# Three half tiles of the gated product made by ScalarE and GpSimd in place of VectorE, and all calls in another order

**Trace summary.** One profiled execution on the slowest core, in us unless ns is written; L12 is line 12 of the kernel. 1 busy time (PEld: TensorE's weight loads), 2 busy tenths in 40 slices (PEclk: granted clock), 3 DMA queues, 4 the chain that ended last, 5 costly groups with the idle time before them and its releaser, 6 DMA issues.

```text
span 84.4 us, 2742 instructions
## 1 busy us (share of the span) xinstructions
PE 77.3 (92%) x1035; PEld 56.4 (67%) x1035; DVE 66.8 (79%) x160; ACT 57.1 (68%) x101; POOL 47.2 (56%) x117
## 2 busy tenths in 40 slices
PE   5999999999999999999999998999968899998840
PEld 2367748798889878788787787575535565765530
DVE  3564986996847988997799993589999999999740
ACT  0615376999879984234079978947469999985630
POOL 5650488789992006379584846303887309668030
PEclk9999999999999999999999999999999999999997
DMA  1876899970000049400000297600000000110233
GB/s 15 235 241 238 190 378 353 380 309 25 0 8 0 4 82 83 91 0 12 0 0 8 59 189 143 113 0 0 0 0 0 0 0 0 62 41 29 66 124 124
DMA packets 11748, 7.60 MB, mean 90 GB/s; under 512 B 6552, under 2 KB 11480, under 8 KB 11736
## 3 DMA queue, kind: packets, MB, share of 16 engines
q1 hardware_dynamic: 11068, 6.93, 31.5%
q10 hardware_dynamic: 668, 0.51, 1.9%
HBM read 4.95 MB, written 0.92 MB: 69 GB/s over the span
## 4 chain that ended last, share of the span: by engine, by line
PE 68%; DVE 12%; issue 5%; DMA 4%; ACT 3%; POOL 3%; ACTq 1%; POOLq 0%; DVEq 0%
PE bank L985 36%; PE sc L985 14%; PE bank L1115 9%; DVE amax L909 4%; DMA ctx_sb<-in_ctx_dram 4%; DVE h_sb L902 4%; PE bank L1139 3%; PE bank L1052 2%; ACT hT L638 2%; PE bank L1200 2%; POOL wf_sb L350 2%; PE bank L1044 1%; DVE amax L871 1%; ACT wf_sb L692 1%; DVE stats L856 1%
## 5 line engine op out<-in xcount | busy, mean ns | idle before, releaser
L985 PE MATMUL sc<-wT,xqT 128*128 128x512 bf16 x56 | 13.7, 380 | 1.3 <-DVE h_sb L902 1.3
L692 ACT ACTIVATE wf_sb<-sc,s_out 128x512 f32<-128x512 f32 x14 | 9.4, 707 | 3.1 <-PE sc L985 1.9
L350 POOL TENSOR_SCALAR wf_sb<-h_sb,r_tok 128x512 f32<-128x512 f32 x9 | 6.2, 696 | 8.5 <-DVE r_tok L923 8.3
L902 DVE SCALAR_TENSOR_TENSOR h_sb<-sc,s_out,wf_sb 128x512 f32<-128x512 f32 x14 | 9.9, 745 | 1.1 <-ACT wf_sb L692 1.1
L428 ACT ACTIVATE pT<-bank 128x448 f32<-128x448 f32 x16 | 7.9, 546 | 4.2 <-PE bank L1115 3.9
L985 PEld LDWEIGHTS bank<-v_wide,pT 128*64 128x64 f32 x256 | 8.2, 138 | 2.4 <-issue 2.3
L985 PEld LDWEIGHTS sc<-wT,xqT 128*128 128x128 bf16 x56 | 5.1, 98 | 6.9 <-DVE h_sb L902 2.4
L810 DVE TENSOR_REDUCE mx<-sc 128x16 f32<-128x896 f32 x8 | 8.7, 1088 | 1.2 <-PE sc L985 1.2
L985 PE MATMUL bank<-v_wide,pT 128*64 128x34 f32 x256 | 9.0, 225 | 0.4 <-issue 0.3
L502 POOL TENSOR_SCALAR veps<-mv 128x1 f32<-128x1 f32 x13 | 2.5, 192 | 11.4 <-DVE mv L865 7.6
L819 DVE TENSOR_TENSOR shifted<-sc,mx 128x896 f32<-128x896 f32 x8 | 8.7, 1086 | 0.1
(11 more groups left out here) (115 smaller groups left out, 158.1 us busy)
## 6 DMA issues: line engine op xcount, KB each, us to landing
wf_sb<-in_L_ffn_w_gate_dram SPq DMA_DIRECT2D x1, 1024.0 KB, 5.6
wf_sb<-in_L_ffn_w_up_dram SPq DMA_DIRECT2D x1, 1024.0 KB, 9.5
wf_sb<-in_L_ffn_w_down_dram SPq DMA_DIRECT2D x1, 1024.0 KB, 11.5
out_dram<-k_wide SPq DMA_DIRECT2D x7, 128.0 KB, 1.8
x_sb<-in_x_dram SPq DMA_DIRECT2D x1, 512.0 KB, 4.8
wq_sb<-in_L_xattn_Wq_dram ACTq DMA_DIRECT2D x1, 256.0 KB, 3.6
x_sb<-in_x_dram SPq DMA_DIRECT2D x1, 256.0 KB, 3.9
wo_sb<-in_L_xattn_Wout_dram SPq DMA_DIRECT2D x1, 256.0 KB, 6.0
```

The costliest lines, as they stand in the source:

```text
L350: ops.tensor_scalar(h_int[:, t % 2, c, :], h_sb[:, t % 3, GC * c:GC * c + GC], r_tok[:, 1, t:t + 1], CODED, ALU.mult, ALU.add).then_inc(hi ...
L692: nc.scalar.activation(g_sb[:, t % 2, GC * c:GC * c + GC], SC[:, j % 4, :], ACT.Silu, scale=s_out[:, 0, t:t + 1]).then_inc(silu_ready, 1)
L902: nc.vector.scalar_tensor_tensor(h_sb[:, t % 3, cols], SC[:, j % 4, :], s_out[:, 1, t:t + 1], g_sb[:, t % 2, cols], ALU.mult, ALU.mult).th ...
L985: return nc.tensor.matmul(*a, **k)
```

**Old kernel.**

- time, median of 3 runs: 86.26 us (86.23 to 86.41)
- span of the profiled execution, first to last instruction: 84.4 us
- mean granted TensorE clock: 0.995
- busy: TensorE matmul: 77.3 us (92%)
- busy: VectorE: 66.8 us (79%)
- busy: ScalarE: 57.1 us (68%)
- busy: GpSimd: 47.2 us (56%)
- chain that ended last: TensorE 68%, VectorE 12%, issue 5%, DMA 4%, ScalarE 3%, GpSimd 3%

**Reference program.**

```python
x = x + xattn(layernorm(x), ctx_512, Wq, Wkv_expand, Wout)
x = x + ffn(layernorm(x), w_gate, w_up, w_down)

def quant_weight(w):
    scale = mean(abs(w)) + 1e-5
    return clip(round(w / scale), -1, 1), scale

def quant_act(x):                      # one scale for each token
    s = max(abs(x), axis=-1) / 127 + 1e-5
    return clip(round(x / s), -128, 127), s

def ffn(x, w_gate, w_up, w_down):
    gate = silu(qlinear(x, w_gate))    # qlinear: xq @ wq.T * xs * ws
    up = qlinear(x, w_up)
    return qlinear(gate * up, w_down)
```

**Change tried.** For half 0 of the tiles 2, 3 and 4 ScalarE copies the up bank out of PSUM, multiplied by its scale, into `u_sb` (space of the third weight in `wf_sb`, free after the last sign), and GpSimd multiplies this by silu(gate) into `h_sb`. The bank is free for TensorE when the copy is done. The slot loops and their tables give way to one written list of calls for each engine, in another order, and the banks of the small jobs are numbered by it. Among what moves: the signs of the last weight's two pieces stand behind the load of the silu table, the second `wkvT` job stands ahead of `ctxT`, and the last tile's transposes stand before the down product of tile 5.

```diff
+PRODUCER = [('vector', 'vector'), ('vector', 'vector'), ('gpsimd', 'vector'), ('gpsimd', 'vector'), ('gpsimd', 'vector'),
+    ('vector', 'vector'), ('vector', 'vector')]
...
+        u_sb = wf_sb[:, 2, :].rearrange("p (n i) -> p n i", n=4)
...
+        def produced(t, c):
+            if PRODUCER[t][c] == "vector":
+                return h_ready, made_by("vector", t, c)
+            return product_ready, made_by("gpsimd", t, c)
+
+        def up_read(t, c):
+            if PRODUCER[t][c] == "vector":
+                return h_ready, made_by("vector", t, c)
+            return up_copied, made_by("gpsimd", t, c)
...
# GpSimd
+            def multiply_gated(t, c):
+                n = made_by("gpsimd", t, c)
+                pool.wait_ge(silu_ready, NG * t + c + 1)
+                pool.wait_ge(up_copied, n)
+                if t >= 3:
+                    pool.wait_ge(*rounded(t - 3, c))
+                nc.gpsimd.tensor_tensor(h_sb[:, t % 3, GC * c:GC * c + GC], u_sb[:, (n - 1) % 4, :],
+                                        g_sb[:, t % 2, GC * c:GC * c + GC], ALU.mult).then_inc(product_ready, 1)
...
# ScalarE
+            def copy_up(t, c):
+                n = made_by("gpsimd", t, c)
+                act.wait_ge(gu_scale_ready, t + 1)
+                j = 4 * t + 2 * c + 1
+                act.wait_ge(gu_written, j + 1)
+                if n == 1:
+                    act.wait_ge(tern_ready, 3 * NPIECE)
+                if n > 4:
+                    act.wait_ge(product_ready, n - 4)
+                copy(u_sb[:, (n - 1) % 4, :], SC[:, j % 4, :], scale=s_out[:, 1, t:t + 1]).then_inc(up_copied, 1)
...
+            table(ACT.Silu)
+            silu_gate(0, 0)
+            ternary_signs(4)
+            silu_gate(0, 1)
+            read('xqT', 2)
+            read('aT', 6)
+            silu_gate(1, 0)
+            read('aT', 7)
+            silu_gate(1, 1)
+            ternary_signs(5)
+            read('xqT', 3)
+            silu_gate(2, 0)
+            copy_up(2, 0)
+            read_sum(5)
...
# VectorE
+            def gated_maxima(t):
+                if PRODUCER[t][0] != PRODUCER[t][1]:
+                    dve.wait_ge(*produced(t, 0))
+                dve.wait_ge(*produced(t, 1))
...
+            gate_times_up(2, 1)
+            token_maxima(5)
+            token_scales(5)
+            invert_token_scales(5)
+            gated_maxima(2)
...
# TensorE
+            job('wkvT', 0)
+            job('wkvT', 1)
+            warm_up(1)
+            job('ctxT', 0)
...
+            transpose_scores(7)
+            gate_up(0, 0)
+            products_with_v(6)
+            products_with_v(7)
+            gate_up(0, 1)
...
+            transpose_gated(5)
+            down_projection(4)
+            transpose_gated(6)
+            down_projection(5)
+            down_projection(6)
```

More of the change, by code:

```diff
@@ L142, in xattn_ffn @@
     SCALE = float(HD) ** -0.5
[L143 to L152, removed]
-    DV = 1
[L155 to L165, removed]
+    assert T % P == 0 and S <= Q and HALVES == 2 and NG == 2 and KT <= 512 and NT == 7 and L == Q
+    DV = 1
     def ht_halves(t):
         return [("ht", t, 0), ("ht", t, 1)] if t == NT - 1 else [("ht", t, None)]
[L171 to L186, removed]
+    misc_no = {job: n for n, job in enumerate(JOBS)}
     with ExitStack() as ctx:
@@ L516, in normalise, with first_power @@
                                         ALU.add, ALU.mult).then_inc(ready, 1)
[L518 to L526, removed]
+            def first_power(t):
                 pool.wait_ge(veps_first, t + 1)
@@ L581, in round_weights @@
[L581 to L593, removed]
@@ new lines, in _ @@
+            power(3)
+            normalise_first(3)
+            power(4)
+            normalise_first(4)
+            moments_to_factors(5)
+            power(5)
+            normalise_first(5)
+            widen_k(1, 1, 1)
+            moments_to_factors(6)
+            widen_k(1, 1, 0)
+            half_identity()
+            widen_k(1, 0, 0)
+            round_weights(0)
+            round_weights(1)
+            moments_to_factors(7)
+            power(6)
+            power(7)
+            normalise_first(6)
@@ new lines, in _ @@
+            normalise_second(0)
+            round_weights(2)
+            moments_to_factors(8)
+            round_weights(3)
+            widen_k(1, 0, 1)
+            power(8)
+            gate_up_scales(0)
+            round_weights(4)
+            normalise_second(1)
+            moments_to_factors(9)
+            power(9)
+            round_tokens(0)
+            moments_to_factors(10)
+            power(10)
+            round_tokens(1)
+            normalise_second(2)
+            round_weights(5)
@@ new lines, in _ @@
+            gate_up_scales(1)
+            moments_to_factors(11)
+            normalise_second(3)
+            gate_up_scales(2)
+            power(11)
+            round_tokens(2)
+            round_tokens(3)
+            normalise_second(4)
+            gate_up_scales(3)
+            round_gated(0, 0)
+            round_tokens(4)
+            moments_to_factors(12)
+            power(12)
+            down_scales(0)
+            multiply_gated(2, 0)
+            normalise_second(5)
+            gate_up_scales(4)
@@ new lines, in _ @@
+            round_gated(0, 1)
+            round_tokens(5)
+            multiply_gated(3, 0)
+            round_gated(1, 1)
+            gate_up_scales(5)
+            moments_to_factors(13)
+            power(13)
+            normalise_second(6)
+            multiply_gated(4, 0)
+            down_scales(1)
+            round_tokens(6)
+            down_scales(2)
+            round_gated(3, 0)
+            gate_up_scales(6)
+            add_residual(0)
+            round_gated(3, 1)
+            round_gated(4, 0)
@@ L625, in _ @@
+            round_gated(4, 1)
+            down_scales(3)
+            add_residual(1)
+            round_gated(5, 0)
+            round_gated(5, 1)
+            down_scales(4)
+            down_scales(5)
+            add_residual(2)
+            down_scales(6)
+            add_residual(5)
         @block.scalar
@@ L727, in _, with read @@
-            for s in range(NT_SLOT0, SLOTS):
-                if s == NT_SLOT0 and s not in AT_BEHIND:
-                    read_attention(s - 2)
-                exponentials(s)
-                if s == NT_SLOT0 and s in AT_BEHIND:
-                    read_attention(s - 2)
-                read_misc_banks(s, 0, None)
-                silu_gate(s, 0)
-                if s == NT_SLOT0:
-                    read_attention(s - 1)
-                silu_gate(s, 1)
-                read_sum(s)
-                read_gated(s)
-                scale_down_product(s)
-                round_gated(s - 1, 0)
-                round_gated(s - 1, 1)
+            def read(*job):
+                read_misc(act, copy, job)
@@ new lines, in read_sum, with silu_gate @@
+            def read_sum(t):
+                n = misc_no[("op", t)]
+                act.wait_ge(stats_ready, NT + t + 1)
+                copy(x_sb[:, t, :], MI[n % NB][:, 0:C]).then_inc(misc_read[n % NB], 1)
+            def silu_gate(t, c):
+                act.wait_ge(gu_scale_ready, t + 1)
+                j = 4 * t + 2 * c
+                act.wait_ge(gu_written, j + 1)
+                if t >= 2:
+                    act.wait_ge(*produced(t - 2, c))
+                nc.scalar.activation(g_sb[:, t % 2, GC * c:GC * c + GC], SC[:, j % 4, :], ACT.Silu,
+                                     scale=s_out[:, 0, t:t + 1]).then_inc(silu_ready, 1)
@@ new lines, in scale_down_product @@
+            def scale_down_product(t):
+                n = misc_no[("dn", t)]
+                act.wait_ge(misc_written, n + 1)
+                act.wait_ge(dn_scale_ready, t + 1)
+                nc.scalar.activation(o_sb[:, t, :], MI[n % NB][:, 0:C], ACT.Copy,
+                                     scale=s_out[:, 2, t:t + 1]).then_inc(misc_read[n % NB], 1)
+            read('wkvT', 1)
+            read('ctxT', 0)
+            read('xT', 0)
+            read('wqT', 0)
+            read('q', 0, 1)
@@ new lines, in _ @@
+            read('k', 1, (0, 4), (1,))
+            read('k', 0, (1, 4), (1,))
+            read('k', 1, (0, 4), (0,))
+            read('k', 0, (1, 4), (0,))
+            read('xT', 1)
+            read('v', 0)
+            sum_magnitudes(0)
+            read('xT', 3)
+            read('tr', 0, 0)
+            read('tr', 0, 1)
+            read('mean', 0)
+            read('q', 2, 4)
+            sum_magnitudes(1)
+            read('aT', 0)
+            read('tr', 1, 0)
+            read('tr', 1, 1)
@@ new lines, in _ @@
+            read('v', 1)
+            read('v', 3)
+            read('aT', 1)
+            read('tr', 2, 0)
+            read('tr', 2, 1)
+            sum_magnitudes(2)
+            read('aT', 2)
+            read('tr', 3, 0)
+            read('tr', 3, 1)
+            read('mean', 1)
+            ternary_signs(0)
+            read('aT', 3)
```

(330 more changed lines are left out.)

679 lines of the change are left out of this document (215 added, 464 removed), and 11 rows, old and new, of the table JOBS.

**Estimate beforehand.** TensorE was taken to bound the kernel until about 54 us, then VectorE until the last gated product. Of 2.1 us removed, TensorE's and ScalarE's fullness should leave about 1.1 us: 86.26 - 1.1 = 85.1 us, range 84.2 to 86.3 us.

**Effect.** Faster: a run takes 1.5% less time than it did.

The changed kernel took 85.02 us (84.78 to 85.41, 4 runs) against 86.34 us (86.23 to 86.67, 4 runs) of the kernel before, measured beside it: ratio 0.985, 95% interval 0.981 to 0.989. Two more measurements on other chips gave 0.988 (0.984 to 0.992; 85.41 against 86.11 us) and 0.985 (0.980 to 0.990; 85.44 against 86.52 us). So it is faster by 1.2 to 1.5% by the ratios; the medians are 0.7 to 1.3 us apart.

A forecast was written before the change was run, and what follows sets the result against it.

The forecast's parts named there:

- two terms that I had put at nothing: Forecast: reordering attention calls, before about 54 us, changes little; the chain after the last reciprocal stays as long as before.
- Reordering the attention calls should change little.: Until about 54 us TensorE sets the pace, its chain of waits nearly all matmuls, so reordering there gains little.
- 2.1 us off VectorE, of which 1.1 us would stay.: Gated-product stage: three products of 0.70 us leave VectorE's path; TensorE's and ScalarE's fullness leaves about 1.1 us gain.
- just fits: ScalarE, 55 to 75 us: 4.1 us added against 3.65 us idle, with some 2 us of other reads moved away.
- 4.1 less 2: ScalarE: 4.1 us of added copies and sign pieces, less some 2 us of other reads moved out of the stage.
- After the last reciprocal the chain is as long as before.: After 78.57 us, rounding, transposes, copy, down projection and store take as long as before.
- the place of the last tile's transposes: At the end, transposes ahead of tile 5's down product cost nothing, since that product still fills the wait for the copy.
- The way to the other side: Gated-product stage: ScalarE's 4.1 us and GpSimd's 1.4 us product set the pace, costing 2.4 us: 86.6 us; slower 0.21.

**Why the prediction had the time right and two of its steps wrong.**

**The time.** I predicted 85.1 us (86.26 less 1.1 is 85.16), in 84.2 to 86.3 us. The kernel took 85.02 us, and 85.41 and 85.44 us on two other chips. In part that is luck: two terms that I had put at nothing were wrong in opposite directions, a gain of 0.8 us ahead of VectorE's stage and a loss of 1.1 us behind it, and the stage between them gained 1.8 us where I had 1.1 us. The start of the profiled execution took 0.3 us more, and the sum is 1.2 us.

**Main cause.** I put the whole gain on moving three products off VectorE and gave the reordering nothing. The new order of the calls carries most of the measured gain, and without it there is none. With the new order and all 14 products on VectorE the kernel took 85.31 us against 86.34 us, and 85.63 against 86.52 us on another chip, 0.9 to 1.0 us less. The changed kernel beside the latter took 85.44 us, another 0.2 us less. The moved products in the old order made it slower: 92.1 us as I first placed them on GpSimd, 87.2 us (ratio 1.010) placed earlier.

The two parts gain in different places. The order gains its 0.8 us ahead of the first row maximum of the gated products; from there to the end the order alone took 27.80 us, the kernel before 27.73 us. The moved products gain behind it, in the new order only: 27.03 us to the end. So by the profiles each is worth about 0.8 us, and the whole times show less of the products. That this is the varying start of the kernel, told in the last section, fits the spans but is not settled.

**"Reordering the attention calls should change little."** This step failed. TensorE had been busy all the way, but the order in which it does its work decides when the next stage gets its inputs. The new order puts the last transposed scores and the first gate product ahead of the last two products with v. The trace of ScalarE, before and then after:

```profile
52.05 1.28 ACT L628 ACT_TABLE_LOAD   x1
...
53.46 0.34 ACT L638 ACTIVATE attnT<-bank 128x224 f32<-128x224 f32 x1
53.69 0.38 ACT L638 ACTIVATE xqT<-bank 128x256 bf16<-128x256 f16 x1
53.96 0.69 ACT L692 ACTIVATE wf_sb<-sc,s_out 128x512 f32<-128x512 f32 x1
```

```profile
50.96 1.28 ACT L602 ACT_TABLE_LOAD   x1
...
52.36 0.67 ACT L643 ACTIVATE wf_sb<-sc,s_out 128x512 f32<-128x512 f32 x1
52.93 1.14 ACT L629 ACTIVATE tern<-wf_sb,minus_magic 128x1024 bf16<-128x1024 f32 x1
```

The table load starts 1.1 us earlier and the first silu 1.6 us earlier. Half of that reaches VectorE: from the scores of pair 6 to the first row maximum it is 14.6 us in place of 15.4 us, in every profile of the new order. The other calls that moved ahead of that maximum moved with it; no run put this piece back alone.

**2.1 us off VectorE, of which 1.1 us would stay.** VectorE's stage from the first row maximum to its last reciprocal shortened by 1.76 us, from 21.90 to 20.14 us. The order makes 0.85 us of it with no product moved: behind a maximum of 1.19 us the next tile's products start 1.10 us after its start, where before the scale that depends on the maximum came next, 1.26 us after the start of one of 1.22 us. The products make the other 0.91 us. They took 1.78 us of busy time off VectorE (20.27 to 18.49 us) in place of 2.1 us, and its idle time rose by 0.87 us: it waited 0.52 and 0.36 us for ScalarE's silu and 0.32 us for a layer norm of GpSimd, where the order alone had one wait of 0.23 us.

The sizes of single calls held: the product took 1.28 us where I had estimated 1.4 us, the copy 0.68 to 0.72 us for 0.6 us, the sign 1.14 us also behind the silu table. ScalarE "just fits" held in sum, with 19.3 us busy of the 20 from 55 to 75, but not as I reckoned it: one of the two signs ran at 52.93 us, ahead of that stretch, and its busy time there rose by 3.0 us where 4.1 less 2 would make 2.1 us. I had not seen that GpSimd and ScalarE, nearly full, then need each call at its exact place: with the product behind a layer norm in GpSimd's list and all else in the old order, VectorE stood idle for 7.2 us.

**"After the last reciprocal the chain is as long as before."** This failed too: it is 6.89 us in place of 5.83 us. VectorE finished 2.26 us earlier, but TensorE had not done its other work by then and ran without a gap from 76.60 to 80.12 us. The order alone already lengthened this stretch, to 6.75 and 6.81 us. I had taken the place of the last tile's transposes as neutral, and that was wrong as well: with the down product of tile 5 put back ahead of them, the last stretch took 7.58 us. So 1.1 us of the 2.26 us was given back to TensorE at the end.

**The way to the other side.** I named ScalarE's load and the product between silu and maximum as the way to 86.6 us. In the old order this happened, at 87.2 us: ScalarE was busy for all of 65 to 75 us, and VectorE waited 1.33 us for a silu and 0.42 us for the product. In the new order it did not.

**What to carry to other kernels.**

Where every engine is over 80% busy in a stage, as here from the first row maximum to the last reciprocal of the changed kernel, the order of the calls on each engine is worth as much as the work moved: price an offload by where the helper's list can take it, not by its duration, and cost a reordering as carefully as a moved operation. Cut both spans at the same few marks; a right total can hide a stage that gained and a tail that gave back. Between two calls that depend on each other, place one that does not, and behind the last dependent step check which engine still has work queued.

**What the runs showed of the hardware.**

VectorE's rounding of 512 columns within SBUF took 1.17 us while GpSimd added and scaled in SBUF, and 0.48 us with GpSimd's addition held back until it was done and the last scale moved ahead. The two in the changed kernel:

```profile
76.65 1.17 DVE L274 TENSOR_SCALAR wf_sb<-h_sb,r_tok 128x512 f32<-128x512 f32 x1
76.79 0.73 POOL L507 TENSOR_TENSOR k_wide<-k_wide,x_sb 128x256 f32<-128x256 f32 x1
```

The Trainium skill, "SBUF — State Buffer", section "SBUF: two separate sides", says that VectorE in a two-port mode and GpSimd take one shared pair of ports by a lock: whoever starts first holds it for the whole instruction, and the other waits. The trace agrees that one waits for the other: the rounding ended at 77.82 us, 0.30 us after the addition, and GpSimd's last scale next to it took 0.40 us in place of 0.20 us. It does not agree on who waits, since the rounding's record starts 0.14 us ahead of the addition's and the addition still took its usual 0.73 us; why stays open, and no run shows the rounding's mode.

The first 6 us of the new order came in two forms. In the two profiles of the new order with all products on VectorE, TensorE's 32 small matmuls of the key and value weights took 1.15 and 1.31 us, in the three of the changed kernel 1.97 to 1.98 us, in all of them at a granted clock of 1.00:

```profile
3.81 1.97 PE L1052 MATMUL bank<-ident,wkv_sb 128*64 128x64 f32 x32
```

```profile
3.95 1.15 PE L1052 MATMUL bank<-ident,wkv_sb 128*64 128x64 f32 x32 [0.18 <-DMA wkv_sb<-_L_xattn_Wkv_expand_dram]
```

The second line is from the changed kernel with TensorE's down product of tile 5 put back ahead of the last transposes, whose head is the same program as that of the changed kernel. Between 0.3 and 0.8 us at the scores of pair 6 go with it (41.09 to 41.23 us against 41.55 to 41.92 us). I take it for chance: single runs of the changed kernel reach down to 84.50 us, and in the old order the scores of pair 6 started at 41.26 us in one profile and at 41.78 us in that of the products placed earlier. But the runs do not settle it, nor why the matmuls took longer.
